# First attention block of a two-layer transformer piece: projection and attention in one stage, with q and k planes kept on chip

### Which function is being tuned?

```python
# x, ctx: (64 batches, 64 tokens, 128); H = 16 heads of DK = 8
def L0_xattn(q, k, v, Wq, bq, Wk, bk, Wv, bv, Wo, bo, w_rel):
    qh, kh, vh = heads(q @ Wq.T + bq), heads(k @ Wk.T + bk), heads(v @ Wv.T + bv)
    scores = einsum('bhid,bhjd->bhij', qh, kh)
    t = einsum('bhid,rd->bhir', qh, w_rel)                 # bias[i, j] = t[i, i + j]
    attn = softmax((scores + bias) / sqrt(DK))
    return concat(attn @ vh) @ Wo.T + bo

x = x + L0_xattn(layernorm(x), ctx, ctx, ...)              # the change acts here
x = x + L0_ffn(layernorm(x), ...)                          # 8 experts, top 2
x = x + L1_xattn(ctx, ctx, layernorm(x), ...)
x = x + L1_ffn(layernorm(x), ...)                          # 8 experts, fixed capacity
```

### What does the change do?

`prepare`, `project0` and `attend0` become one stage, `front`, without barriers between them. The q and k planes stay in SBUF (`q_planes`, `k_planes`) and are not stored to DRAM. The output channels of q and k are permuted, so that a plane's partition is row times 8 plus head pair (`heads_by_row`). The Q and K tiles have three buffers instead of two and are filled from SBUF by 18 transfers per group: six of 16 rows for Q, and twelve of 8 rows for K, one per half of a head pair. K's zeros are written once. In the K tile each batch's 2 x 64 keys lie in one run, so that a run which a K transfer writes is 64 bf16 values, 128 bytes, and 256 such runs make a transfer of 32 KB. The values of all pairs are made in the projection, into `V_dense`, and VectorE copies them per pair into the V tile. The Wrel tile is built by VectorE instead of 12 transfers, and the biases of the experts come in as rows that TensorE turns, instead of transfers of 4-byte pieces.

```diff
 def load_planes(sp, T, g, v):
-    for par in range(2):
-        for s in range(3):
-            row = par * 48 + s * 16
-            sp.dma_start(T.Q[v][row:row + 16, :, :],
-                         T.q_dram[2 * TERM_HIGH[s] + par, :, ds(g * AT, AT)]
-                         .rearrange("(hp r) t -> r hp t", r=16)).then_inc(T.planes_in[v], 16)
-            sp.dma_start(T.K[v][row:row + 16, :, :],
-                         T.k_dram[TERM_W[s], :, ds(g * 2 * AT, 2 * AT)]
-                         .rearrange("(hp r) t -> r hp t", r=16)).then_inc(T.planes_in[v], 16)
+    for s in range(3):
+        for par in range(2):
+            row = s * 32 + par * 16
+            sp.dma_start(T.Q[v][row:row + 16, :, :], T.q_planes[:, 2 * TERM_HIGH[s] + par, ds(g * AT, AT)])\
+                .then_inc(T.planes_in[v], 16)
+            for h2 in range(2):
+                sp.dma_start(T.K[v][row + h2 * DK:row + (h2 + 1) * DK, :, :, h2, :],
+                             T.k_planes[h2 * 64:h2 * 64 + 64, TERM_W[s], ds(g, 1), :]).then_inc(T.planes_in[v], 16)
-LOADS = 6 + 6
+LOADS = 6 + 12
...
+        T.Q = Q = [a.sb(f"Q{v}", [QROWS, HP, AT], BF16) for v in range(BUFS)]
+        T.K = K = [a.sb(f"K{v}", [QROWS, HP, 2 * AG, 2, SEQ], BF16) for v in range(BUFS)]
+        T.q_planes = q_planes = a.sb("q_planes", [P, 4, NT], BF16)
+        T.k_planes = k_planes = a.sb("k_planes", [P, 2, AGROUPS, AT], BF16)
+        V_dense = a.sb("V_dense", [P, 2, TILES, D], BF16)
...
+                sp.wait_ge(k_zero, BUFS)
+                sp.wait_ge(q_low, 2)
+                sp.wait_ge(k_low, 1)
+                load_planes(sp, T, 0, 0)
+                group(6)
+                group(7)
+                load_planes(sp, T, 1, 1)
+                sp.wait_ge(q_low, 4)
+                sp.wait_ge(k_low, 2)
+                load_planes(sp, T, 2, 2)
...
+                def load(g, v):
+                    sp.wait_ge(st_ready, 2 * AG * (g - BUFS + 1))
+                    load_planes(sp, T, g, v)
...
-                def values(p, u):
-                    pe.wait_ge(cg_ready, p + 1)
-                    at_least(pe, v_ready, 2 * p)
-                    for b in range(2):
-                        last = pe.matmul(v_ps[:, b * P:(b + 1) * P],
-                                         cg[u % 2][:, b, :, :], T.WT[:, 2, :], start=True, stop=True)
-                    last.then_inc(v_done, 1)
...
+                        for t in range(G):
+                            n = (g * G + t) * P
+                            last = pe.matmul(v_ps[w][:, t * P:(t + 1) * P], T.ctxT[:, n:n + P], T.WT[:, 2, :],
+                                             start=True, stop=True)
+                        last.then_inc(v_done, 1)
...
+                        for b in range(2):
+                            made = V_dense[64 * b:64 * b + 64, :, ds(q, 1), :].rearrange(
+                                "p a n (hp h d) -> p a (n hp) h d", hp=HP, h=2)
+                            for h2 in range(2):
+                                dve.tensor_copy(V[w][64 * h2:64 * h2 + 64, :, :, b, h2, 0:DK], made[:, :, :, h2, :])\
+                                    .then_inc(v_ready, 1)
...
-STAGES = ((prepare, project0, attend0),
+STAGES = ((front,),
```

More of the change, by code:

```diff
@@ L45 @@
 AGROUPS = NT // AT
+BUFS = 3
 LN_EPS = 1e-5
@@ L120, in windows @@
     return bass.AP(tensor=row.tensor, offset=row.offset, ap=[row.ap[0], (2, SEQ // 2), (1, SEQ)])
[L123 to L168, removed]
-                for par in range(2):
-                    for s in range(3):
[L171 to L246, removed]
-                    if kind in ("small", "gates"):
-                        continue
-                    dve.wait_ge(high_done, n + 1)
-                    out, src = result(kind, ring[n % 4], e, 1)
-                    high, _ = result(kind, ring[n % 4], e, 0)
-                    dve.tensor_tensor(out, src, high, ALU.subtract).then_inc(low_done, 1)
-                dve.wait_ge(iotas, 3)
-                dve.tensor_scalar(T.row_i[:, :], T.row_i[:, :], DK, None, ALU.bitwise_and).then_inc(owned, 1)
-                dve.wait_ge(owned, 2)
-                dve.tensor_scalar(T.owns[:, 0:1], T.row_i[:, 0:1], 0.0, None, ALU.is_equal)
-                dve.tensor_scalar(T.owns[:, 1:2], T.row_i[:, 1:2], 0.0, None, ALU.is_gt)
-                dve.tensor_copy(T.iotaB[:, :], T.iota_i[:, :])
-                dve.tensor_copy(T.iotaP[:, :], T.iota_p[:, :])
-                for n, bo in enumerate((T.bo0, T.bo1)):
-                    dve.wait_ge(fold_turned, n + 1)
-                    dve.tensor_copy(bv_t[:, n, :], fold[n][:, 0:P]).then_inc(fold_copied, 1)
-                    dve.wait_ge(folded, n + 1)
-                    dve.tensor_tensor(bo[:, :], bo[:, :], fold[n][:, P:2 * P], ALU.add)
@@ L478, in attend0 @@
-def attend0(nc, I, T):
-    with ExitStack() as ctx:
-        a = Alloc(nc, ctx, "attend0")
-        Q, K, planes_in = T.Q, T.K, T.planes_in
-        cg = [a.sb(f"cg{v}", [P, 2, 2, SEQ]) for v in range(2)]
+    for s in range(3):
[6 more added lines that the diff above has]
+                             T.k_planes[h2 * 64:h2 * 64 + 64, TERM_W[s], ds(g, 1), :]).then_inc(T.planes_in[v], 16)
@@ L498, in attend0 @@
         headsT = a.sb("headsT", [P, P])
+        small = probs[:, :, :].rearrange("p a (w d) -> p (a w) d", d=P)
+        later = a.sb("later", [P, 4, P])
+        gates = a.sb("gates", [E, 2, P])
+        bias_rows = a.sb("bias_rows", [E, 2, F0])
+        bv_cols = a.sb("bv_cols", [P, 2])
+        bv_t = a.sb("bv_t", [P, 2, P])
+        ln = Norm(a, T)
+        cx = [scores[n // 2][:, n % 2 * GT:(n % 2 + 1) * GT].rearrange("p (n d) -> p n d", d=D) for n in range(4)]
+        xnT = [a.sb(f"xnT{v}", [P, GT]) for v in range(2)]
@@ new lines, in front @@
+        x_in = [a.sem(f"x_in{g}") for g in range(GROUPS)]
+        c_in = [a.sem(f"c_in{g}") for g in range(GROUPS)]
+        T.bias_in = a.sem("bias_in")
+        T.planes_in = planes_in = [a.sem(f"planes_in{v}") for v in range(BUFS)]
+        ident_set, ident_ready, iotas, owned, consts, sel_ready, q_zero, k_zero, v_set = (
+            a.sem(n) for n in ("ident_set", "ident_ready", "iotas", "owned", "consts", "sel_ready", "q_zero",
+                               "k_zero", "v_set"))
+        w_turned, w_copied, rel_rep, rel_turned, rel_high, rel_low, rel_ready, bv_ready, folded, bo_ready = (
+            a.sem(n) for n in ("w_turned", "w_copied", "rel_rep", "rel_turned", "rel_high", "rel_low", "rel_ready",
+                               "bv_ready", "folded", "bo_ready"))
@@ L510, in attend0 @@
                                "heads_ready", "ht_done", "ht_copied", "y_done", "x_done"))
+        x_d = I["x"].rearrange("b s d -> (b s) d").rearrange("(n p) d -> p n d", p=P)
+        c_d = I["ctx_1024"].rearrange("b s d -> (b s) d").rearrange("(n p) d -> p n d", p=P)
         BEFORE = 3 * SEQ // 8
-        PAIRS = 2 * AG
+        PAIRS, PEELED = BUFS * AG, 8
+        LATE_A, LATE_B = 2, 3
         def steps(eng, step):
-            for u in range(PAIRS):
-                step(u, u)
-            with eng.Fori(1, TILES // PAIRS) as it:
-                for u in range(PAIRS):
-                    step(it * PAIRS + u, u)
-            for u in range(3):
-                step(TILES + u, u)
+            for p in range(PEELED):
+                step(p, p % PAIRS)
+            with eng.Fori(0, (TILES - PEELED) // PAIRS) as it:
+                for n in range(PEELED, PEELED + PAIRS):
+                    step(it * PAIRS + n, n % PAIRS)
+            for p in range(TILES, TILES + 3):
+                step(p, p % PAIRS)
@@ L544, in by_bank, with by_half, rows_by_head, heads_by_row @@
+        def by_half(row, part):
+            return half(row.rearrange("p (n i) -> p n i", i=SEQ), part)
         def by_bank(row):
             return row.rearrange("p (n i) -> p n i", i=SEQ // 2)
+        def rows_by_head(ap):
+            return ap.rearrange("p j (h r) -> p j h r", r=16)
+        def heads_by_row(ap):
+            return ap.rearrange("p j (r h) -> p j h r", r=16)
         with nc.Block() as block:
@@ L549, in _, with group @@
             def _(sp):
-                def load(it):
-                    for v in range(2):
-                        g = 2 * it + v
-                        at_least(sp, st_ready, 2 * AG * (g - 1))
-                        if not isinstance(g, int) or g > 1:
-                            load_planes(sp, T, g, v)
-                rounds(sp, AGROUPS // 2, load)
+                def group(g):
+                    at_least(sp, ct_done, g - 3)
+                    sp.dma_start(cx[g % 4], c_d[:, g * G:(g + 1) * G, :]).then_inc(c_in[g], 16)
+                    sp.dma_start(T.X[:, g * G:(g + 1) * G, :], x_d[:, g * G:(g + 1) * G, :]).then_inc(x_in[g], 16)
@@ new lines, in _ @@
+                group(0)
+                for par in range(2):
+                    sp.dma_start(wrel_in[:, par, :], I["L0_xattn_w_rel"][par:par + P, :]).then_inc(rel_in, 16)
```

(182 more changed lines are left out.)

374 lines of the change are left out of this document (186 added, 188 removed).

### What did one profiled run look like?

The page is one execution under the profiler, slowest core; times in us unless marked ns, Lnnn a source line. Parts: engine busy times, 40 slices in busy tenths (PEclk is TensorE's granted clock), DMA queues, the critical chain, the costliest instruction groups (busy, mean ns, idle before and its releaser), DMA issues. The chain is left out here.

```text
span 982.9 us, 24957 instructions
## 1 busy us (share of the span) xinstructions
PE 653.1 (66%) x7907; PEld 557.7 (57%) x7908; DVE 613.0 (62%) x1733; ACT 514.0 (52%) x1011; POOL 341.1 (35%) x398
## 2 busy tenths in 40 slices
PE   1261599999976451038699599706777724599977
PEld 1130588898965341037699599704565611277766
DVE  1292366777768741018588388615665839889987
ACT  1182466676752131017588488603445309888864
POOL 6351244444446177759300000067770700000000
PEclk9997699999985555559799799956878555599999
DMA  6489498999907252134122022122220011000002
GB/s 64 95 279 166 113 107 99 104 112 108 108 6 213 73 159 74 51 101 141 55 67 67 24 66 66 30 69 65 67 63 0 1 33 59 0 1 0 0 22 64
DMA packets 104326, 73.54 MB, mean 75 GB/s; under 512 B 17712, under 2 KB 97728, under 8 KB 104128
## 3 DMA queue, kind: packets, MB, share of 16 engines
q1 hardware_dynamic: 97184, 59.20, 32.0%
q0 software_dynamic: 6064, 13.19, 5.1%
q10 hardware_dynamic: 1008, 0.26, 0.1%
HBM read 45.10 MB, written 24.99 MB: 71 GB/s over the span
## 5 line engine op out<-in xcount | busy, mean ns | idle before, releaser
L1299 POOL DMA_INDIRECT attend_rows<-ys_dram,build_slot x64 | 64.1, 1001 | 185.2 <-POOLq L115 166.7
L1207 ACT ACTIVATE experts_gated<-experts_g_ps,build_gb 102x256 f32<-102x256 f32 x156 | 64.7, 466 | 103.0 <-PE experts_g_ps L1179 103.0
L582 POOL TENSOR_TENSOR attend_split<-attend_probs,attend_split 128x512 bf16<-128x512 f32 x64 | 72.9, 1159 | 97.9 <-ACT attend_probs L720 97.9
L1240 DVE SCALAR_TENSOR_TENSOR experts_z<-experts_u_ps,build_ub,experts_gated 102x256 f32<-102x256 f32 x156 | 68.0, 478 | 20.3 <-issue 10.2
L952 POOL DMA_INDIRECT xs_dram<-build_XHL,build_slot x64 | 61.5, 960 | 37.2 <-issue 19.2
L1179 PE MATMUL experts_g_ps<-experts_xt,part_WG 128*102 128x256 bf16 x468 | 68.2, 285 | 1.5 <-issue 1.3
L1166 PE MATMUL experts_xt_ps<-build_identB,experts_xs 128*128 128x128 bf16 x156 | 16.1, 230 | 77.3 <-issue 77.3
L1191 PE MATMUL experts_y_ps<-part_WD,experts_hh 102*128 x936 | 62.6, 224 | 6.9 <-issue 3.9
L1179 PE MATMUL experts_u_ps<-experts_xt,part_WU 128*102 128x256 bf16 x468 | 66.6, 280 | 0.0
L1226 DVE COPY experts_xt<-experts_xt_ps 128x512 bf16<-128x512 bf16 x39 | 16.2, 415 | 76.9 <-PE experts_xt_ps L1166 76.9
L1191 PEld LDWEIGHTS experts_y_ps<-part_WD,experts_hh 102*128 102x128 bf16 x936 | 58.0, 100 | 9.4 <-issue 8.1
(11 more groups left out here) (291 smaller groups left out, 1826.5 us busy)
## 6 DMA issues: line engine op xcount, KB each, us to landing
part_K<-k_dram SPq DMA_DIRECT2D x96, 128.0 KB, 5.6
part_Q<-q_dram SPq DMA_DIRECT2D x96, 64.0 KB, 5.0
xs_dram<-route_zeros SPq DMA_DIRECT2D x13, 384.0 KB, 5.1
experts_xs<-xs_dram SPq DMA_DIRECT2D x39, 128.0 KB, 2.4
ys_dram<-experts_ys SPq DMA_DIRECT2D x39, 128.0 KB, 1.9
q_dram<-project_q_split SPq DMA_DIRECT2D x8, 512.0 KB, 2.9
k_dram<-project_k_split SPq DMA_DIRECT2D x8, 512.0 KB, 4.0
experts_w<-in_L_ffn_w_dram POOLq DMA_DIRECT2D x16, 256.0 KB, 3.4
```

The costliest lines, as they stand in the source:

```text
L582: pool.tensor_tensor(by_half(split[w][:, 1, :], bank), by_bank(probs[:, bank, :]), by_half(split[w][:, 0, :], bank), ALU.subtract).then_in ...
L1207: last = act.activation(gated[j][:, c * ST:(c + 1) * ST], g_ps[j][0:R0, c * ST:(c + 1) * ST], ACT.Identity, bias=one(T.gb[:, ds(e, 1), j * ...
L1240: last = dve.scalar_tensor_tensor(z[j][:, c * ST:(c + 1) * ST], u_ps[j][0:R0, c * ST:(c + 1) * ST], one(T.ub[:, ds(e, 1), j * HC + c:j * H ...
L1299: pool.indirect_dma_start(rows[g % 2][:, t, k, :], None, T.ys_dram[:, :], bass.IndirectOffsetOnAxis(ap=T.slot[:, k, g * G + t:g * G + t + ...
```

### What were the times without the change?

| what | value |
|---|---|
| time, median of 3 | 985.54 us |
| profiled execution, its own time | 984.66 us |
| its span | 982.9 us |
| PE busy | 653.1 us, 66% |
| DVE busy | 613.0 us, 62% |
| ACT busy | 514.0 us, 52% |
| POOL busy | 341.1 us, 35% |
| q1, the queue of the hardware DMA | 97184 packets, 59.20 MB, 32.0% of 16 engines |
| part_K<-k_dram, 128.0 KB each | 96 transfers, median 5.6 us to landing |
| part_Q<-q_dram, 64.0 KB each | 96 transfers, median 5.0 us to landing |

### What was predicted before the run?

The loads, not TensorE, were taken to bound attention: starting at 28 us, at 12.5 us per group, they end near 234 and attention near 252, 45 us less than 297. That gave 942 us, range 908 to 1030.

### Faster or slower?

The kernel now needs 3.5% more time.

The kernel became slower: 1020.49 us against 985.36 us before, medians of four runs each; the ratio is 1.035, with a 95% interval of 1.031 to 1.039. The profiled execution took 1019.21 us, its span is 1017.4 us.

The account below looks back on a forecast made before the run.

Parts of the forecast that it names:

- an earlier start of attention: Ahead of attention: without small transfers, two barriers and the DRAM trip, it begins near 65 us instead of 107.9, 43 less.
- 12.5 us per group: Loads of Q and K planes during attention: they set its pace, within an estimated 12 to 18 us per group.
- TensorE alone needing 10: Attention: without the value products TensorE alone would need about 10 us per group, 160 us in all.
- the value products: Attention: TensorE loses these products, 15.3 us of 125.
- The warning: Loads in attention: K's 128-byte runs keep Wrel's 1.2 us pace, time about 1030 us; slower by over 1% had 0.29.
- strongest way to slower: Loads in attention: 128-byte runs make 18 us per group, attention ends near 340 us, time about 1030 us.
- a first load at 28 us: During the projection: three buffers let loads start at 28 us, with three groups landed by 71.
- the 18 us that it left behind the last load: End of attention: the last loads end near 234 us and attention near 252.
- packets of 20 ns: K loads: at 20 ns per packet over half the engines, 32 KB takes 0.7 us; K takes 8 to 15 us per group.
- the old rate of Q: Q loads in attention: at the rate before the change they take 3.6 us per group.
- 5 us per group: Projection: it begins near 20 us and takes about 5 us for each of its 8 groups.
- the forecast gain: Attention: it would end near 252 us, 45 us less than 297.

### Why was the prediction wrong?

**What was forecast.** 942 us, by an earlier start of attention (65 us instead of 107.9) and by loads that would set its pace at 12.5 us per group of two pairs, with TensorE alone needing 10. Measured: 1020.49 us, start at 84.6 us, 15.6 us per group.

**The main cause: the copies of the values sit in a closed chain through VectorE.** The step that failed is the pace of attention. The forecast weighed only TensorE and the loads, took the value products off TensorE, 15.3 us of 125, and put what replaces them at nothing. VectorE now copies four pieces per pair into the V tile, between the heads of one pair and the maxima of the next. The weighing, reciprocals, heads, copies, maxima, shift, subtraction of the maximum and the next weighing follow each other with no slack, and a turn took 7.3 us in the trace, of which 2.1 were the copies. Before, VectorE had 0.62 us of work for the V tile in this step, and it lay over a transpose for which VectorE waits. Moved within the step into time in which VectorE waited anyway, the same copies took 0.95 us, and the kernel took 989.07 us: 31 of the 35 us lost came back by a change of order alone.

**Half of the copies' time was waiting for GpSimd.** In the slower kernel one copy took 1135 ns, until GpSimd's subtraction beside it ended, where the shortest took 190 ns. With that subtraction cut to 32 of 512 columns the four copies took 0.96 instead of 2.1 us in the same place, and the kernel 998.63 us. The Trainium skill, SBUF — State Buffer, section "SBUF: two separate sides", says that VectorE, in some of its modes, and GpSimd take one shared pair of ports as a lock, whoever starts first, for the whole instruction; the trace agrees, with the copy that ends 0.06 us behind GpSimd.

The projection has rows that look alike, but no run takes one of the two away. GpSimd's addition of 4 columns took 4.72 us beside a memset of VectorE and the work behind it, and 0.20 in the kernel before. VectorE's normalization took 815 ns a piece in the middle of the projection, with subtractions and additions of GpSimd beside it, and 340 before. The rows are from the timeline of the kernel after, from its groups of instructions from 43 to 83 us, and from those of the kernel before from 44 to 60 us.

```profile
16.41 4.72 POOL L151 TENSOR_TENSOR front_ln_var<-front_ln_mv,build_eps 128x4 f32<-128x4 f32 x1 [4.61 <-DVE front_ln_mv L146]
...
17.05 3.47 DVE L694 MEMSET front_q_planes<- 128x4096 f32 x1 [0.80 <-issue]
...
L160 DVE TENSOR_SCALAR front_ln_xn<-build_X,front_ln_mv,front_ln_rstd 128x128 f32<-128x128 f32 x20 | 15.1, 815 | 6.4 <-POOL front_ln_rstd L154 6.4
...
L303 DVE TENSOR_SCALAR project_ln_xn<-build_X,project_ln_mv,project_ln_rstd 128x128 f32<-128x128 f32 (+1 forms) x16 | 4.4, 340 | 2.9 <-POOL project_ln_rstd L297 2.9
```

**The warning named the right time for the wrong reason.** The forecast's strongest way to slower was that transfers in 128-byte runs would take 18 us per group, and the time about 1030 us with attention ending near 340 us. (Its own schedule, a first load at 28 us, sixteen groups at 18 us and the 18 us that it left behind the last load, gives 334 us.) The time came within 10 us of 1030 by luck: with thirteen of the sixteen groups' loads left out the kernel took 1020.68 us, no less than with them. The loads were only the second limit, just below the first: in the slower kernel their issue took 13 us of the 15 per group. With the copies out of the way they cost 30 us (989.07 with the loads, 958.71 without thirteen of them).

**The size of the loads.** The 12.5 us per group of the forecast stood on packets of 20 ns and the old rate of Q, with no cost of issue. With the copies moved, and so with the loads pressed, they took 14.7 us per group; with K written in runs of 512 bytes besides, the same bytes and rows but keys in the wrong columns, 12.8 us, and the kernel 970.21 us. There the limit looks to be the issue, at 0.60 to 0.70 us for each of 18 transfers; before, the 12 transfers from DRAM took 0.32 to 0.39 us each to issue, with few exceptions. So 12.5 was near the measured figures by luck: the issue alone takes that long. The Trainium skill, DMA: Bandwidth & Descriptors, section "Why small descriptors are slow (HBM only)", says that transfers from SBUF to SBUF do not suffer from short pieces; here they did, by 19 us of the kernel's time (989.07 against 970.21).

**TensorE's own 10 us per group did not show.** With the copies moved and thirteen loads left out a group took 11.6 us, against 11.8 before, though TensorE had fewer products. What had bound it before, its own work at a clock of 0.99, gave way to the same chain through VectorE, with TensorE at 0.90 and waiting for the shift.

**The start.** The trip through DRAM and the barriers did go, but attention began at 84.6 us, not 65. The first planes were ready at 34.9 us instead of 28, and the products that make q for the eight groups then followed 7.4 us apart on average (from 30.95 to 82.71), where the forecast had 5 us per group. Some of it lies in TensorE's order: the transposes of weights for later stages stand ahead of the q products of the first two groups, and wait 5.1 and 4.7 us for VectorE's low half of the values.

```profile
30.07 1.09 PE L441 MATMUL front_bank<-build_identF,front_later 128*128 128x128 f32 x4 [5.13 <-DVE front_V_dense L678]
...
41.07 0.26 PE L447 MATMUL front_bank<-build_identF,front_gates 8*128 8x8 f32 x2 [4.66 <-DVE front_V_dense L678]
```

The late start cost 20 us of the forecast gain; no run divides them between these waits, the 4.72 us addition and the slower normalization.

**What stays open.** TensorE's clock fell from 0.99 to 0.67 in the same stretch of attention. With the copies moved and thirteen loads left out it was 0.90; with GpSimd's subtraction cut short it was 0.50, though TensorE was busy for 123.75 of 125 us there. So the runs do not say what set the clock, nor exactly how many us of the loss it added by itself. An estimate from the busy times of the traces: the three steps of TensorE in the chain (transpose of the maxima, subtraction of the maximum, weighing) took 2.1 us per pair from 150 to 275 us, against 1.7 before, which is some 12 us for the 32 pairs if all of it fell on the chain. In the turn of 7.3 us they took 0.33, 0.64 and 0.77 us, as before the change, and the chain was long all the same. Nor do the runs say why pressed loads of 128-byte runs took 14.7 us per group, where the slower kernel issued one in 13.

### What carries over to other kernels?

When work is moved off the fullest engine, draw the chain of waits of one step and ask whether the engine that takes the work is a link of it, however idle it is on average: VectorE was busy for 70% of the stretch (72% before) and set its pace. Place the new work in the gap where that engine waits for another, and away from GpSimd instructions that run at the same time, where the trace shows the two waiting for each other. Price small transfers by the issue as well as by bytes, and look for the second limit before trusting a gain from the first.

### What did the runs show of the hardware?

- A copy of VectorE from SBUF to SBUF, 64 x 128 bf16, took 189 to 245 ns in attention (150 to 275 us) with GpSimd's subtraction cut short, and 1135 ns for one with the whole subtraction beside it.
- In the kernel with the subtraction cut short the granted clock stayed at 0.50, the 1.2 GHz level, from 150 to 275 us while TensorE was busy for 123.75 of the 125 us; the kernel before had 0.99, nearly all at the 2.4 GHz level, with 121.25 us busy.
- An issue of a transfer from SBUF to SBUF took mostly 0.60 to 0.72 us on the sync queue, with runs of 128 and of 512 bytes alike, against 0.32 to 0.39 us for nearly all of the transfers from DRAM before, which were as large or larger.
- The share of the DMA engines did not follow the bytes: the same transfers in 128-byte runs stood at 0.30 with 53 GB/s in the slower kernel and at 0.79 with 54 GB/s when the loads were pressed; with 512-byte runs it was 0.24 at 61 GB/s.
